# Audio tower on 8 cores: the wide products of the Grassmann matrix sorted and made twice, its pieces cast by two engines, one kept tile less, one key low part moved

## The chip, the cores and the metric

The kernel runs on the 8 cores of one Trainium2 chip. The batch of 64 is cut into 8 parts of 8, one for each core; the cores exchange nothing. The time is that of the slowest core in device microseconds, the median of 3 runs. One more execution was profiled, and each row below comes from it. Core 0 was the slowest there, and rows are of core 0 unless the group says otherwise.

## The reference, cut to what matters

```
h = conv1d(sign(x), sign(kernel)) with batch norm           # (64, 248, 64)
h = h + attention(layernorm(h))
h = h + ffn(layernorm(h))

attention, for each of 8 heads of 8 channels:
  qgr, kgr = the Q factors of qr(q) and qr(k) over the 248 tokens
  a = concat(q k^T * scale, (q k^T)^2 * riem_scale, (qgr kgr^T)^2 * grassman_scale)
  a = conv_w @ batch_norm(a) + conv_b ;  out = softmax(a) @ v ;  out @ w_proj
ffn:  H = gelu(z W1 + b1);  the one of 8 experts with the largest gate;  prob * (H Wd[e] + bd[e])
```

A square of an inner product over 8 channels is an inner product over the 36 products of pairs of channels. So the kernel builds for each token 3 tiles of such products for q, 3 for the Grassmann part g and 3 for k, and the whole mixed score of a head is one inner product of three tiles "F" (a mix of q and g tiles with the head's weights) with the three k tiles. Instead of qgr and kgr the kernel works out, from Gram matrices, a matrix M (8x8 for each batch element and head) with which g = M q has the inner products of qgr with k. Matmuls run on numbers rounded to a short form (fp32r); each factor is split into a high part (rounded) and a low part (what rounding took off), and three products high x high, high x low and low x high stand for one exact product.

## The kernel before, in words

Tokens of two batch elements lie side by side in one row of 496 columns, so a core has 4 pairs (p = 0 to 3). Each pair has 16 slots (S = 16 p + s): in a slot TensorE makes the scores of two heads for one half of one batch element (`scores`, L1097: 2 halves "o" of 9 matmuls: 3 with Fh and fkh, 3 with Fh and fkl, 3 with Fl and fkh), one projection or product of the next pair (`feature`), and turns the probabilities of two slots earlier (`turn`, L1115). VectorE finds the row maximum (`row_max`, L1906), ScalarE takes the exponentials (L1392), and so on. Each engine has its own list of instructions in an order written out by hand, and semaphores tie them.

**F tiles.** 96 tiles, numbered n, in order of head unit, half and ft. ScalarE scales the q tile into a PSUM bank (`scaled`, L1322), VectorE adds the scaled g tile (`mixed`, L1823), then the high part Fh is rounded (`high`; by ScalarE at L1467 for n = 0 to 5, by VectorE at L1812 afterwards) and the low part Fl is subtracted by GpSimd (`low`, L1612), one after another. Tiles in `KEPT` are an exception: `mixed` writes them to PSUM and VectorE itself subtracts their low part (`kept_part`, L1838). In the kernel before these are tiles 1, 3 and 5. `lows(n)` counts what GpSimd has done below tile n, and TensorE waits with it before the low x high matmuls of the tiles. During slot 0 it waits tile by tile, afterwards in threes, in slots whose number divides by 4.

**The prologue around M.** VectorE works out the matrices (`grassmann`), and writes the block matrix `spread` in two halves (`probT`, L2050), each with its `spread_ready`. TensorE waits for them in `m_products` (L1219) and makes 12 x 2 products of 64x64 by 16 columns into `M_BANK`; each product is two matmul records in the trace. Between the two halves stand 3 matmuls that only fill time (`keep_busy`, L1174). VectorE then makes from that bank "pieces" n = 0, 2, 3, 4, 5 of `mbh` (high, a cast, L2059) and `mbl` (low, a subtraction, L2061), high and low in turns; ScalarE copies piece 0 to piece 1, its twin, in both (L1514). TensorE multiplies pieces (0, 1) for `T_G1`, (2, 3) for `T_G2` and (4, 5) for `T_G3` with q (L1040), with one `keep_busy` between them; `PIECES_OF` says how many VectorE pieces each waits for. ScalarE copies the G1 result (`ga`, L1335) and squares it. VectorE multiplies G2 and G3 with it (L1862) and takes the first F tiles in this order: G2, mixed 0, mixed 1, G3, mixed 2, mixed 3, kept_part 1, mixed 4, kept_part 3, mixed 5, `low_compact` (L2067), kept_part 5, mixed 6. A second, compact set of M products (8 columns instead of 16) follows for the later pairs.

**The key tiles of the next pair.** VectorE or ScalarE make the k tiles and their high parts in slots 9 to 14, and GpSimd subtracts the low parts (`low_k`, L1635) in slots 11, 13 and 14 of pair 0, after the F tiles of that slot in slots 11 and 13, and ahead of them in slot 14 (`key_low_first`).

Of the kernel before, what the change touches and what calls it, by code (L numbers as in the profile page):

```python
# [15 lines left out]
F32 = mybir.dt.float32  # L16
# [41 lines left out]
def audio_tower(nc, x, packs, out):  # L58
# [5 lines left out]
    with ExitStack() as ctx:  # L64
# [677 lines left out]
        PIECES_OF = {T_G1: 2, T_G2: 6, T_G3: 10}  # L742
        FIRST_FREED = {5: 1, 7: 3, 9: 7}
        KEPT_FREED = {6: 1, 8: 2, 10: 3}
# [61 lines left out]
        KEPT = (1, 3, 5)  # L806
# [21 lines left out]
        with ExitStack() as st:  # L828
# [8 lines left out]
            twin_ready = sem("twin_ready")  # L837
# [5 lines left out]
            FILL_BANK = 0  # L843
            WALL_THIRDS = ((0, 348), (348, 696), (696, 2 * (E + E * C)))
# [9 lines left out]
            ka, v_raw = oT[:, 0, 0], oT[0:NT, 1, 1, PW - 4 * C:PW]  # L854

# [85 lines left out]
            with nc.Block() as block:  # L941
# [16 lines left out]
                def _(pe):  # L958
# [51 lines left out]
                    def feature(count, k, q, par):  # L1010
# [8 lines left out]
                        if q == 0 and k in (T_G1, T_G2, T_G3):  # L1019

                            pe.wait_ge(piece_ready, PIECES_OF[k])
                            pe.wait_ge(twin_ready, 2)
# [13 lines left out]
                        elif k in (T_G1, T_G2, T_G3):  # L1036
                            n = 2 * (k - T_G1)
                            for b in range(2):
                                for m in (mbh, mbl):
# [146 lines left out]
                    def prologue():  # L1186
# [25 lines left out]
                        def m_products(bank, width, columns, done, fills=0):  # L1212

                            for j in range(12):
                                if j == D // 2:
                                    keep_busy(fills, FILL_BANK)
                                pe.wait_ge(spread_ready, 1 if j < D // 2 else 2)
                                for half in range(2):
                                    mm = pe.matmul(ps[half * C:(half + 1) * C, bank, j * width:(j + 1) * width],  # L1219
                                                   spread[:, j % D].rearrange("p h i -> p (h i)"), columns,  # L1220
                                                   start=True, stop=True)
                            mm.then_inc(done, 1)
# [341 lines left out]
                def _(pool):  # L1564
# [95 lines left out]
                    def key_low_first(p, s):  # L1660

                        return p == 0 and s == NS - 2
# [542 lines left out]
```

## Time and profile before

| | us |
|---|---|
| median of 3 runs | 299.71 (299.37 to 299.73) |
| the profiled execution's own time | 299.76 |
| its span, first to last instruction, slowest core | 298.0 |
| spans of the 8 cores | 297.0 to 298.0 |
| busy: PE, DVE, ACT, POOL | 282.4, 247.3, 217.0, 204.1 |

Engines: PE is TensorE, PEld its weight loads, DVE is VectorE, ACT is ScalarE, POOL is GpSimd. Busy times say little here, since the prologue (up to about 58 us) is a chain over several engines and the slots behind it are a full TensorE. The chain of waits says which stretch is which, and the timelines of the prologue and of the end of pair 0 give the order of instructions there.

### The profile page before, as it was taken

What the parts mean: (1) busy time and instruction counts of PE and PEld (TensorE: products, weight loads), DVE (VectorE), ACT (ScalarE), POOL (GpSimd) and SP (SyncE); (2) the same over time, 40 slices, a digit from 0 to 9 for tenths busy, and PEclk for the clock granted to TensorE, in tenths of its full rate; (3) what the DMA queues carried; (4) which work ended last, traced back from release to release, by engine and by line L of the source; (5) the groups of instructions that cost most, each with busy time, mean ns of one, the idle gap of its engine ahead of it and who ended that gap; (6) DMA issues with size and microseconds to landing.
All of it is one profiled execution on the core that took longest, in us unless ns stands there. A gap on an engine that the chain in (4) does not pass through costs nothing.

```text
span 298.0 us, 6841 instructions; the slowest of 8 cores (297.0 to 298.0 us)
## 1 busy us (share of the span) xinstructions
PE 282.4 (95%) x2539; PEld 254.6 (85%) x2539; DVE 247.3 (83%) x570; ACT 217.0 (73%) x444; POOL 204.1 (68%) x248
## 2 busy tenths in 40 slices
PE   7999799799999999999999999999999998899990
PEld 2678577689989988998998999899899898699990
DVE  2666987999999997999999799999899934588875
ACT  2557757788978896886899688789688687847540
POOL 7383006599978898679997765888746742358885
PEclk9999669999999999999999999999999999999997
DMA  7833000000000000000000000000000000000002
GB/s 170 264 72 72 1 0 2 3 0 0 2 2 0 2 2 2 0 2 0 2 0 3 3 1 2 0 2 0 3 2 0 3 0 2 0 2 1 2 13 55
DMA packets 6517, 5.19 MB, mean 17 GB/s; under 512 B 4589, under 2 KB 5973, under 8 KB 6485
## 3 DMA queue, kind: packets, MB, share of 16 engines
q1 hardware_dynamic: 5753, 4.19, 5.7%
q10 hardware_dynamic: 732, 0.58, 0.7%
q8 instruction: 20, 0.33, 0.5%
q14 instruction: 12, 0.10, 0.1%
HBM read 3.24 MB, written 0.51 MB: 13 GB/s over the span
## 4 chain that ended last, share of the span: by engine, by line
PE 83%; DVE 9%; POOL 2%; ACT 2%; issue 2%; DVEq 0%
PE ps L1097 39%; PE ps L1115 9%; PE ps L1006 7%; PE ps L1130 5%; PE ps L266 3%; PE ps L1182 2%; PE ps L1034 2%; DVE fx L1823 2%; PE ps L1035 2%; POOL Fl L1612 2%; PE ps L1003 1%; PE ps L1040 1%; PE ps L1065 1%; PE ps L1073 1%; PE ps L286 1%
## 5 line engine op out<-in xcount | busy, mean ns | idle before, releaser
L1612 POOL TENSOR_TENSOR Fl<-fx,Fh 128x496 fp32r<-128x496 f32 x93 | 115.9, 1257 | 41.3 <-DVE Fh L1812 37.3
L1097 PE MATMUL ps<-fkh,Fh 128*124 128x248 f32 x384 | 71.6, 293 | 1.6 <-ACT Fh L1467 1.6
L1823 DVE SCALAR_TENSOR_TENSOR fx<-fg,mix,ps 128x496 f32<-128x496 f32 x93 | 67.0, 721 | 0.7 <-ACT ps L1322 0.7
L1097 PE MATMUL ps<-fkh,Fl 128*124 128x248 f32 x384 | 65.6, 278 | 0.5 <-POOL Fl L1612 0.5
L1322 ACT ACTIVATE ps<-fq,mix 128x496 f32<-128x496 f32 x96 | 65.2, 682 | 0.9 <-DVE fx L1823 0.6
L1097 PE MATMUL ps<-fkl,Fh 128*124 128x248 f32 x384 | 64.7, 277 | 0.0
L1812 DVE TENSOR_REDUCE Fh<-fx 128x496 fp32r<-128x496 f32 x90 | 59.5, 661 | 0.0
L1097 PEld LDWEIGHTS ps<-fkh,Fh 128*124 128x124 f32 x384 | 54.0, 186 | 3.8 <-ACT Fh L1467 2.2
L1401 ACT COPY probT<-ps 124x496 f32<-124x496 f32 x62 | 35.5, 573 | 29.1 <-PE ps L1115 28.7
L1392 ACT ACTIVATE prob<-ps,nmax 124x248 f32<-124x248 f32 x128 | 52.5, 464 | 3.8 <-DVE nmax L1906 3.4
L1097 PEld LDWEIGHTS ps<-fkh,Fl 128*124 128x124 f32 x384 | 53.2, 185 | 0.7 <-POOL Fl L1612 0.7
L1906 DVE TENSOR_REDUCE nmax<-ps 124x2 f32<-124x496 f32 x64 | 42.7, 667 | 12.8 <-PE ps L1097 12.5
L1097 PEld LDWEIGHTS ps<-fkl,Fh 128*124 128x124 f32 x384 | 52.9, 185 | 0.0
L1115 PE MATMUL ps<-masks,prob 124*124 124x124 f32 x256 | 38.0, 270 | 0.8 <-ACT probT L1401 0.8
L1115 PEld LDWEIGHTS ps<-masks,prob 124*124 124x124 f32 x256 | 28.6, 138 | 4.3 <-issue 4.3
L1595 POOL TENSOR_TENSOR fg<-fg 124x256 f32<-124x256 f32 (+2 forms) x16 | 15.3, 959 | 0.6
L1130 PE MATMUL ps<-probT,vx 124*9 124x248 f32 x256 | 15.1, 373 | 0.4 <-DVE probT L1797 0.4
L1635 POOL TENSOR_TENSOR fkl<-kx,fkh 128x496 fp32r<-128x496 f32 x12 | 14.9, 1256 | 0.1
L1006 PE MATMUL ps<-wlh,Fl 128*124 128x264 f32 (+1 forms) x64 | 13.0, 284 | 0.0
L1006 PE MATMUL ps<-wlh,Fh 128*124 128x264 f32 (+1 forms) x64 | 12.9, 282 | 0.0
L1006 PE MATMUL ps<-wll,Fh 128*124 128x264 f32 (+1 forms) x64 | 12.9, 282 | 0.0
L1762 DVE SCALAR_TENSOR_TENSOR fg<-late,pick,ps 124x512 f32<-124x512 f32 x16 | 12.0, 748 | 0.6
(260 smaller groups left out, 485.0 us busy)
## 6 DMA issues: line engine op xcount, KB each, us to landing
xt<-in_x SPq DMA_DIRECT2D x3, 224.0 KB, 7.1
late<-in_late SPq DMA_DIRECT2D x1, 644.0 KB, 10.7
oT<-in_wall SPq DMA_DIRECT2D x1, 520.0 KB, 11.2
zs<-zh SPq DMA_DIRECT2D x8, 62.0 KB, 2.1
zs<-zl SPq DMA_DIRECT2D x8, 62.0 KB, 2.1
out_dram<-h_all SPq DMA_DIRECT2D x4, 112.0 KB
wf<-in_wf SPq DMA_DIRECT2D x1, 416.0 KB, 9.0
weights<-in_weights SPq DMA_DIRECT2D x1, 256.0 KB, 7.9
```

The source lines that it names most:

```text
L1006: mm = pe.matmul(dst, hp[:, g % 2, c, at:at + NT], w_[:, c, lo:hi], start=False, stop=hp is hidh and w_ is wlh and c == 1)
L1097: mm = pe.matmul(dst, F_[:, u % 2, o, ft, b * N + t * NT:b * N + (t + 1) * NT], k_[:, par, ft, b * N:(b + 1) * N], start=n == 0, stop=n == ...
L1115: mm = pe.transpose(ps[0:NT, T_BANK, at:at + NT], prob[:, tb, o, mt * NT:(mt + 1) * NT], ident[0:NT, 0:NT])
L1130: mm = pe.matmul(ps[SLOT * j:SLOT * j + VW, O_BANK, b * N:(b + 1) * N], vx[:, par, 2 * b + mt, OG * og + j, :], probT[:, b, mt, j, :], sta ...
L1322: nc.scalar.activation(part(n), fq[:, (par + shift) % 2, ft, :], ACT.Copy, scale=mix[:, 0, ft, head:head + 1]).then_inc(part_ready, 1)
L1392: ins = nc.scalar.activation(prob[:, sp_, o, :], ps[0:NT, score_bank(S), o * N:(o + 1) * N], ACT.Exp, bias=nmax[:, sp_, o:o + 1])
L1401: nc.scalar.copy(probT[:, b, :, j:j + UH, t * NT:(t + 1) * NT], ps[0:NT, T_BANK, 0:2 * UH * NT].rearrange("p (m o n) -> p m o n", m=2, o=U ...
L1595: gp.tensor_tensor(chosen[:, k, 0:m, 0:n], chosen[:, k, 0:m, 0:n], chosen[:, k, 0:m, n:2 * n], ALU.add).then_inc(halved, 1)
L1612: gp.tensor_tensor(Fl[:, u % 2, o, ft, :], fx[:, k % 4], Fh[:, u % 2, o, ft, :].bitcast(F32), ALU.subtract).then_inc(lo_ready, 1)
L1812: return nv.tensor_reduce(dst, src.unsqueeze(2), AX.X, ALU.max)
L1823: nv.scalar_tensor_tensor(out=mixed_tile(n), in0=fg[:, (par + shift) % 2, ft, :], scalar=mix[:, 1, ft, head:head + 1], in1=part(n), op0=AL ...
L1906: nv.tensor_reduce(nmax[:, sp_], ps[0:NT, score_bank(S), 0:PW].rearrange("p (o n) -> p o n", o=UH), AX.X, ALU.max, negate=True).then_inc(n ...
```

## The change

Three parts. **M products:** those that need only the first half of `spread` (columns j = 0 to 3 and 8 to 11) come first, for `M_BANK` and for a second bank `TWIN_BANK`, then the other four j for both banks. `m_products` has no filling matmuls inside, and two of them instead of three behind it. The wait for the bank that the last constants leave stands behind `keep_busy(4)` and counts further. VectorE casts pieces 0 and 1 in one instruction for each of two batch elements and subtracts their low parts likewise (`twins`, `wide_twins`), then casts 2 and 3, subtracts 2 and 3, and subtracts 4 and 5, whose high parts ScalarE casts out of `TWIN_BANK`; ScalarE's two twin copies are gone. **Kept tiles:** `KEPT` is (3, 5), so tile 1 goes by SBUF and GpSimd as the tiles 0, 2 and 4; mixed 6 comes ahead of kept_part 5. **Key low part:** `key_low_first` holds in slot 13 too.

```diff
-        PIECES_OF = {T_G1: 2, T_G2: 6, T_G3: 10}
-        FIRST_FREED = {5: 1, 7: 3, 9: 7}
-        KEPT_FREED = {6: 1, 8: 2, 10: 3}
+        PIECES_OF = {T_G1: 3, T_G2: 8, T_G3: 10}
+        LATE_PIECES = (4, 5)
+        FIRST_FREED = {5: 1, 6: 2, 7: 3, 9: 7}
+        KEPT_FREED = {8: 1, 10: 2}
...
-        KEPT = (1, 3, 5)
+        KEPT = (3, 5)
...
+            TWIN_BANK = FIRST_BANKS[T_G3]
...
+            def wide_piece(n, bank):
+
+                return ps[:, bank, 0:24 * H].rearrange("p (j b h) -> p b h j", b=2, h=H)[:, :, :, n - 1:n - 1 + D]
+
+            def piece(m, n):
+
+                return m[:, :, n].rearrange("p b (h j) -> p b h j", h=H)
+
+            def wide_twins(b):
+
+                wide = ps[:, M_BANK, 0:24 * H].rearrange("p (j b h) -> p b h j", b=2, h=H)
+                return wide[:, b, :, 0:D].unsqueeze(1).broadcast_to([128, 2, H, D])
+
+            def twins(m, b):
+
+                return m[:, b, 0:2].rearrange("p n (h j) -> p n h j", h=H)
...
-                            pe.wait_ge(twin_ready, 2)
...
                             for b in range(2):
+                                if q == 0 and k == T_G1 and b:
+                                    pe.wait_ge(piece_ready, PIECES_OF[k] + 1)
...
-                        def m_products(bank, width, columns, done, fills=0):
-
-                            for j in range(12):
-                                if j == D // 2:
-                                    keep_busy(fills, FILL_BANK)
-                                pe.wait_ge(spread_ready, 1 if j < D // 2 else 2)
-                                for half in range(2):
...
+                        def m_products(banks, width, columns, done):
+
+                            for n, js in enumerate(((0, 1, 2, 3, 8, 9, 10, 11), (4, 5, 6, 7))):
+                                pe.wait_ge(spread_ready, n + 1)
+                                for bank in banks:
+                                    for j in js:
+                                        for half in range(2):
+                                            mm = pe.matmul(ps[half * C:(half + 1) * C, bank, j * width:(j + 1) * width],
+                                                           spread[:, j % D].rearrange("p h i -> p (h i)"), columns,
+                                                           start=True, stop=True)
+                                    if n:
+                                        mm.then_inc(done, 1)
...
-                        pe.wait_ge(rest_free, RESTS_TAKEN[R_WALL + 2])
                         keep_busy(4, FILL_BANK)
-                        m_products(M_BANK, 2 * H, ident[0:BH, 0:2 * H], wide_ready, 3)
-                        keep_busy(3, FILL_BANK)
+                        pe.wait_ge(rest_free, RESTS_TAKEN[R_Y])
+                        m_products((M_BANK, TWIN_BANK), 2 * H, ident[0:BH, 0:2 * H], wide_ready)
+                        keep_busy(2, FILL_BANK)
                         product(T_G1)
-                        keep_busy(1, FILL_BANK + 1)
+                        keep_busy(1, FILL_BANK)
                         product(T_G2)
-                        keep_busy(1, FILL_BANK + 1)
+                        pe.wait_ge(late_piece_ready, 2)
+                        keep_busy(1, TWIN_BANK)
                         product(T_G3)
...
-                        for n, (m, rows) in enumerate(((mbh, 128), (mbl, C))):
-                            act.wait_ge(piece_ready, n + 1)
-                            nc.scalar.copy(m[0:rows, :, 1], m[0:rows, :, 0].bitcast(F32)).then_inc(twin_ready, 1)
+                        act.wait_ge(wide_ready, 2)
+                        for n in LATE_PIECES:
+                            nc.scalar.copy(piece(mbh, n), wide_piece(n, TWIN_BANK)).then_inc(late_piece_ready, 1)
...
-                        return p == 0 and s == NS - 2
+                        return p == 0 and s in (NS - 3, NS - 2)
...
+                        for b in range(2):
+                            nv.tensor_copy(twins(mbh, b), wide_twins(b)).then_inc(piece_ready, 1)
+                        for b in range(2):
+                            dve.wait_ge(piece_ready, b + 1)
+                            nv.tensor_tensor(twins(mbl, b)[0:C], wide_twins(b)[0:C], twins(mbh, b)[0:C].bitcast(F32),
                                              ALU.subtract).then_inc(piece_ready, 1)
+                        high_piece(2)
+                        high_piece(3)
+                        dve.wait_ge(piece_ready, 5)
+                        low_piece(2)
+                        dve.wait_ge(piece_ready, 6)
+                        low_piece(3)
+                        for k, n in enumerate(LATE_PIECES):
+                            dve.wait_ge(late_piece_ready, k + 1)
+                            low_piece(n)
...
                         mixed(0, 3, 0)
-                        kept_part(1)
                         mixed(0, 4, 0)
                         kept_part(3)
                         mixed(0, 5, 0)
                         low_compact()
+                        mixed(0, 6, 0)
                         kept_part(5)
-                        mixed(0, 6, 0)
```

## Rows read from the trace of the kernel before

**Rows 1.** The page's first line.

```profile
span 298.0 us, 6841 instructions; the slowest of 8 cores (297.0 to 298.0 us)
```

**Rows 2.** Chain of waits, up to 90 us: start, us, what.

```profile
53.08 0.67 DVE Fl L1838
...
63.81 0.60 ACT qa L1341
...
67.25 1.02 PE ps L1097 x9
```

**Rows 3.** TensorE, 41.5 to 46.7 us: start, us, engine, line, tiles, shapes, count.

```profile
44.03 0.64 PE L1219 MATMUL ps<-masks,probT 64*64 64x16 f32 x16
...
45.48 1.11 PE L1219 MATMUL ps<-masks,probT 64*64 64x16 f32 x32
```

**Rows 4.** ScalarE, 36 to 50.6 us.

```profile
43.33 0.63 ACT L1471 CAST y_parts<-ps 1x256 fp32r<-1x256 f32 x2
```

**Rows 5.** VectorE, 36 to 50.6 us; in brackets idle time before, and its releaser.

```profile
46.64 0.29 DVE L2059 CAST mbh<-ps 128x128 fp32r<-128x128 f32 x1 [2.25 <-PE ps L1219]
46.97 0.28 DVE L2061 TENSOR_TENSOR mbl<-ps,mbh 64x128 fp32r<-64x128 f32 x1
47.17 0.27 DVE L2059 CAST mbh<-ps 128x128 fp32r<-128x128 f32 x1
...
49.23 0.66 DVE L1862 TENSOR_TENSOR fg<-ps,ga 128x496 f32<-128x496 f32 x1
```

**Rows 6.** All engines, 46 to 72 us.

```profile
48.44 0.28 PE L1040 MATMUL ps<-qs,mbh 128*128 128x248 f32 x1
...
51.41 1.25 POOL L1612 TENSOR_TENSOR Fl<-fx,Fh 128x496 fp32r<-128x496 f32 x1 [2.44 <-ACT Fh L1467]
...
53.20 0.57 ACT L1467 CAST Fh<-ps 128x496 fp32r<-128x496 f32 x1
...
55.52 0.30 DVE L2067 TENSOR_TENSOR mcl<-ps,mch 64x96 fp32r<-64x96 f32 x1
...
56.25 0.67 DVE L1838 TENSOR_TENSOR Fl<-ps,Fh 128x496 fp32r<-128x496 f32 x1 [0.42 <-ACT Fh L1467]
...
56.84 1.36 DVE L1823 SCALAR_TENSOR_TENSOR fx<-fg,mix,ps 128x496 f32<-128x496 f32 x2
...
59.34 0.67 DVE L1906 TENSOR_REDUCE nmax<-ps 124x2 f32<-124x496 f32 x1
```

**Rows 7.** VectorE, GpSimd and TensorE, 92 to 112 us, engine by engine.

```profile
95.80 0.66 DVE L1812 TENSOR_REDUCE fkh<-kx 128x496 fp32r<-128x496 f32 x1
...
102.98 0.66 DVE L1812 TENSOR_REDUCE Fh<-fx 128x496 fp32r<-128x496 f32 x1
...
109.31 0.68 DVE L1906 TENSOR_REDUCE nmax<-ps 124x2 f32<-124x496 f32 x1 [0.21 <-PE ps L1097]
...
98.33 1.26 POOL L1612 TENSOR_TENSOR Fl<-fx,Fh 128x496 fp32r<-128x496 f32 x1 [1.10 <-DVE Fh L1812]
99.55 2.48 POOL L1635 TENSOR_TENSOR fkl<-kx,fkh 128x496 fp32r<-128x496 f32 x2
...
104.77 0.50 PE L1097 MATMUL ps<-fkl,Fh 128*124 128x248 f32 x3
105.74 0.60 PE L1097 MATMUL ps<-fkh,Fl 128*124 128x248 f32 x3 [0.46 <-POOL Fl L1612]
```

**Rows 8.** All cores: span and mean granted clock.

```profile
core 5: 297.4 us, clock 0.972
```

**Rows 9.** Core 5, VectorE, 44 to 51 us.

```profile
45.05 0.29 DVE L2059 CAST mbh<-ps 128x128 fp32r<-128x128 f32 x1 [1.42 <-PE ps L1219]
...
48.59 0.67 DVE L1862 TENSOR_TENSOR fg<-ps,ga 128x496 f32<-128x496 f32 x1 [0.86 <-PE ps L1040]
```

**Rows 10.** Core 5, windows: stretch, us, busy of PE, PEld, DVE, ACT, POOL, clock, DMA, GB/s.

```profile
46.00:47.00 1.00, 0.97 (x5) 0.94 (x5) 0.93 (x5) 0.00 (x0) 1.00 (x2) 0.50 0.00 0
...
49.00:50.00 1.00, 1.00 (x24) 0.87 (x25) 1.00 (x3) 0.77 (x3) 0.00 (x0) 1.00 0.00 0
```

More of the change, by code:

```diff
@@ L836, in audio_tower @@
                 sem("mcl_ready"))
-            twin_ready = sem("twin_ready")
+            late_piece_ready = sem("late_piece_ready")
             qs_high, piece_ready = sem("qs_high"), sem("piece_ready")
@@ L1210, in gather_tops @@
                             mm.then_inc(gathered, 1)
-                        def m_products(bank, width, columns, done, fills=0):
-                            for j in range(12):
-                                if j == D // 2:
-                                    keep_busy(fills, FILL_BANK)
-                                pe.wait_ge(spread_ready, 1 if j < D // 2 else 2)
-                                for half in range(2):
[L1219 to L1222, printed above, removed]
+                        def m_products(banks, width, columns, done):
[9 more added lines that the diff above has]
+                                        mm.then_inc(done, 1)
                         front_tensor(pe, product, gather)
@@ L2054, in grassmann, with high_piece, low_piece @@
                         dve.wait_ge(wide_ready, 1)
-                        wide = ps[:, M_BANK, 0:24 * H].rearrange("p (j b h) -> p b h j", b=2, h=H)
-                        for k, n in enumerate((0, 2, 3, 4, 5)):
-                            sh = max(0, n - 1)
-                            high_part, low_part = (m[:, :, n].rearrange("p b (h j) -> p b h j", h=H) for m in (mbh, mbl))
-                            nv.tensor_copy(high_part, wide[:, :, :, sh:sh + D]).then_inc(piece_ready, 1)
-                            dve.wait_ge(piece_ready, 2 * k + 1)
-                            nv.tensor_tensor(low_part[0:C], wide[0:C, :, :, sh:sh + D], high_part[0:C].bitcast(F32),
-                                             ALU.subtract).then_inc(piece_ready, 1)
+                        def high_piece(n):
+                            nv.tensor_copy(piece(mbh, n), wide_piece(n, M_BANK)).then_inc(piece_ready, 1)
+                        def low_piece(n):
+                            nv.tensor_tensor(piece(mbl, n)[0:C], wide_piece(n, M_BANK)[0:C], piece(mbh, n)[0:C].bitcast(F32),
+                                             ALU.subtract).then_inc(piece_ready, 1)
+                        for b in range(2):
[3 more added lines that the diff above has]
+                            nv.tensor_tensor(twins(mbl, b)[0:C], wide_twins(b)[0:C], twins(mbh, b)[0:C].bitcast(F32),
+                                             ALU.subtract).then_inc(piece_ready, 1)
+                        high_piece(2)
[7 more added lines that the diff above has]
+                            low_piece(n)
                     def low_compact():
```

2 lines of the change are left out of this document (1 added, 1 removed).

## The prediction

> **What bounds the kernel now.** I read the list of cores first: 297.0 to 298.0 us of span, core 0 last [rows 1]. Then the chain of waits. From 65 us on it is TensorE almost without a break, nine score matmuls after nine, 1.02 / 9 = 0.113 us each; ahead of that it runs through VectorE and ScalarE [rows 2]. So two things can be gained: the time at which TensorE's full stretch begins, and holes within it. Within it, the list of TensorE's waits has one large one, for GpSimd at 105 us [rows 7]. The timelines then say what sets the beginning. Between 46.6 and 63 us VectorE has almost no idle time: one wait of 0.42 us for a ScalarE cast [rows 6]. The last handover is its row maxima, ScalarE's exponentials behind them and ScalarE's copy `qa` at 63.81, for which TensorE's next projection waits [rows 2]. A microsecond off VectorE's list before 59.34 [rows 6] is therefore a microsecond off the end, as long as no other engine is late.
>
> **M products.** A small record costs (1.11 - 0.64) / 16 = 0.029 us start to start, and the first 16 take 0.64 [rows 3]. Before, the bank is done at 45.48 + 1.11 = 46.59. After, `M_BANK` is done after 32 + 32 + 16 = 80 records: 44.03 + 0.64 + 64 x 0.029 = 46.53 (VectorE, idle for 2.25 before 46.64, has written the second half of `spread` by 44.4 [rows 5], long before record 65). The 32 records more take the place of the 3 fills, which last from 44.03 + 0.57 to 45.48, some 0.9 us [rows 3]. So VectorE starts at 46.6, as now; I take -0.04. `TWIN_BANK` follows 16 records later, at 47.0. The bank that it uses is free after the first of two casts, 43.33 + 0.35 [rows 4], before 44.03: this wait costs nothing; if it were late, its price would be the time beyond 44.03. For small matmuls the Trainium skill (TensorE: Matmul & The Clock Gate, section "Wait — 56ns, not 53.3ns?") gives a floor of about 25 ns start to start. By it the 80 records would be done 0.3 us earlier; the trace shows 29, and that is used.
>
> **Pieces.** Ten VectorE instructions before, ten after, of 128 elements a row as now. A subtraction right behind its own cast starts 0.33 after it; an instruction that waits for nothing starts 0.20 after the one before [rows 5]. Before, five pairs take 49.23 - 46.64 = 2.59. After, with casts ahead of subtractions, every step is 0.20: subtractions of 0 and 1 end at 46.60 + 3 x 0.20 + 0.28 = 47.5, those of 2 and 3 at 48.3, the last at 48.7. ScalarE's two casts out of the second bank, at most 0.63 / 2 = 0.32 each by its casts of 256 elements [rows 4], are done by 47.7, before VectorE asks at 48.2. That looks like 0.55 saved, but G2 is what VectorE needs next, and G2 now waits for 8 pieces (48.3) where it waited for 6 (48.27 by the same pattern). Four matmuls start at 48.44 [rows 6], and the result is there 0.33 + 0.28 later, at 49.06. So VectorE's G2 product moves from 49.23 to about 49.10: **-0.13**. Bounds: +0.2 (steps of 0.25 instead of 0.20) to -0.2.
>
> **Tile 1 no longer kept.** VectorE loses one subtraction, at 53.08; the next instruction starts 0.58 later: **-0.58** [rows 2]. `kept_part(3)` now needs ScalarE's cast of tile 3, 53.20 - 0.13 + 0.57 = 53.64, and starts at 53.67 instead of 53.59: **+0.08**. `low_compact`, at 55.52, comes 0.63 earlier, at 54.89, and mixed 6 can follow at 55.12. It waits for GpSimd's low parts 0, 1 and 2: 51.41 - 0.13 + 3 x 1.25 = 55.03 [rows 6], just in time. Mixed 6 then fills the hole ahead of `kept_part(5)` (55.52 + 0.23 to 56.25): **-0.50** [rows 6]. Mixed 7, at 56.84 + 0.64 = 57.48 before, comes at 57.48 - 0.13 - 0.58 + 0.08 - 0.50 = 56.35, which is -1.13, and the row maximum at 59.34 likewise. If GpSimd's three subtractions come late by x, x is lost. What is late next? GpSimd's low part of tile 4 is done at 55.03 + 1.25 = 56.3, and slot 0's scores end some 0.9 us behind that, at 57.2. The row maximum wants them at 58.2, so 1.0 us of cover is left. Low part 2 comes 0.5 later to TensorE than now, within that cover. Range of this part: 0.6 (the deletion alone) to 1.3.
>
> **Key low part.** GpSimd idles 1.10 before 98.33, its two key subtractions stand at 99.55, and TensorE later waits for the third F tile behind them: its matmuls start at 105.74, and behind the three of 104.77 they could at 105.11: 0.63 [rows 7]. The key's high part is ready at 95.80 + 0.66 = 96.46, so one subtraction of 1.25 fits into the hole. The F tile of 98.33 then starts at 98.47, the next two at 100.9 and 102.2, and the third no longer waits for GpSimd but for VectorE's cast, 102.98 + 0.66: it runs 103.7 to 104.95, before 105.11. **-0.6**. VectorE is behind in this stretch and catches TensorE only at 109.31 [rows 7], but no wait of TensorE on it stands between, so I let the gain through; bounds 0 and 0.63. All these times move with the first gain, since VectorE is led by TensorE's scores there.
>
> **Clock.** Core 5 shows what a lost clock costs at this place. In a prologue 1.6 us ahead of core 0's, its granted clock stood at 0.50 (1.2 GHz) between 46 and 47 us, and at 1.00 again from 49 on [rows 10]. Before that TensorE had done the 48 small records, with fills between and behind. From the first cast to the G2 product it took 48.59 - 45.05 = 3.54 where core 0 took 2.59 [rows 5, 9], so **0.95**. It still ended 0.6 ahead of core 0 [rows 1, 8]. After the change TensorE runs 96 small records in one block of 2.8 us, and nothing wide stands inside. I expect most cores to lose the clock somewhere around G1 and G2. But a core whose full clock came early has also an early prologue, and the last core is the one whose clock came last; there the fall, if any, meets only G2: 4 matmuls at half the rate, 0.21 instead of some 0.11 us, about 0.4. I take half of it: **+0.2**, bounds 0 and 0.95. The same page of the Trainium skill says (section "What's actually happening") that the default state is throttled and activity releases it; by that rule the change risks the clock at each core, which is the third rival.
>
> **Sum.** -0.13 - 0.58 + 0.08 - 0.50 - 0.6 + 0.2 = -1.53 us against the profiled execution's own 299.76 (span 298.0 and 1.8 around it), which gives 298.23; the median of the runs, 299.71, lies 0.05 lower. **298.2 us.** Its own range is 297.8 to 298.7.
>
> **Rivals.** *(1) The gain at 105 us doesn't pass.* For it: VectorE is full until 109.31 and can't itself go faster [rows 7]; against it: TensorE has three score banks in hand. 298.23 + 0.6 = 298.8. *(2) Fall at the last core with its whole price.* For it: core 5; against it: that core had its small block at the worst place. 298.23 + 0.75 = 299.0. *(3) The other side: the clock stays at 1.2 GHz into the slots.* The unbroken small block, then waits for pieces and a second small block, give TensorE little wide work until the first scores. If it then takes slots 1 and 2 at half rate, 36 score matmuls at 0.21 instead of 0.113 cost 3.4 us, less the 1.0 of cover, and 0.4 for G2: 298.23 - 0.2 + 2.8 = 300.8. It decides once the clock is still down when slot 1 begins, near 57 us; a loss that ends before slot 1 is covered. Against it: core 5 had its clock back by 49 us. *(4) The change doesn't do what it says:* GpSimd with one tile more (1.25 us) hands over late, so mixed 6 and slot 0 wait, and the 0.5 hole and part of the 0.58 only move to another place, with nothing at 105 us. 299.4.
>
> **Chances.** Forecast 0.55, (1) 0.14, (2) 0.13, (3) 0.11, (4) 0.07. A measurement of this kernel tells about 0.2% (0.6 us) from no change. Faster: the forecast, (1) and nearly all of (2), 0.81; the same: what is left of (2) and most of (4), 0.08; slower: (3), 0.11. The range takes in the first three and part of (4), and below it the bounds of the pieces and of the clock: 297.6 to 299.4.
>
> **What would show it.** VectorE's G2 product no more than 0.2 us earlier, though the pieces end 0.5 earlier; mixed 6 right behind `low_compact` with no idle time, and the first row maximum 1.1 us earlier than 59.34 relative to the first small record (44.03); no idle time of TensorE for GpSimd near 104 us; granted clock 0.50 on several cores between 46 and 50 us, ended before 57. The prediction is wrong if G2's matmuls stay where they are and VectorE waits for them, if `M_BANK` is done later than 2.6 us behind the first small record, or if the wait at 105 us reappears within the next two slots.

## The result, and the profile after

Over 22 runs of each kernel on one chip the changed kernel takes 299.0 us (298.25 to 300.02) and the kernel before 299.73 (299.35 to 300.15). The ratio is 0.9979, with a 95% interval of 0.9970 to 0.9988. It is faster by 0.6 to 0.7 us, where 1.5 had been forecast. Executions in which the cores of one die ran some per cent longer at a lower clock are left out of the ratios and counts here and below. The profiled execution took 298.84 us. Its page begins:

```profile
span 297.0 us, 6929 instructions; the slowest of 8 cores (295.0 to 297.0 us)
## 1 busy us (share of the span) xinstructions
PE 281.2 (95%) x2583; PEld 256.2 (86%) x2583; DVE 246.4 (83%) x569; ACT 216.6 (73%) x444; POOL 205.6 (69%) x249
```

The span of the slowest core fell by 1.0 [rows 1]. The list of cores says more (span, mean granted TensorE clock):

```profile
core 0: 297.0 us, clock 0.969
...
core 3: 296.0 us, clock 0.973
core 4: 295.0 us, clock 0.977
...
core 7: 296.2 us, clock 0.974
```

Seven cores end between 295.0 and 296.2, one at 297.0. I therefore read two cores: core 3, which kept its clock from 41.3 us on, and core 0, which didn't.

**Core 3 does what the sum said.** VectorE's timeline on core 3 of the changed kernel (start, us, line, tiles, shapes, count; in brackets idle time before, and its releaser):

```profile
46.25 0.49 DVE L2088 CAST mbh<-ps 128x128 fp32r<-128x128 f32 x2 [2.18 <-PE ps L1239]
46.65 0.47 DVE L2091 TENSOR_TENSOR mbl<-ps,mbh 64x128 fp32r<-64x128 f32 x2
...
48.74 0.68 DVE L1884 TENSOR_TENSOR fg<-ps,ga 128x496 f32<-128x496 f32 x1 [0.42 <-PE ps L1060]
...
54.57 0.32 DVE L2106 TENSOR_TENSOR mcl<-ps,mch 64x96 fp32r<-64x96 f32 x1
54.80 0.72 DVE L1845 SCALAR_TENSOR_TENSOR fx<-fg,mix,ps 128x496 f32<-128x496 f32 x1
55.44 0.66 DVE L1860 TENSOR_TENSOR Fl<-ps,Fh 128x496 fp32r<-128x496 f32 x1
...
57.88 0.66 DVE L1928 TENSOR_REDUCE nmax<-ps 124x2 f32<-124x496 f32 x1
```

Here is TensorE on the same core, with the one block that the first cast waits for, and the projection that takes up `qa`:

```profile
43.69 2.98 PE L1239 MATMUL ps<-masks,probT 64*64 64x16 f32 x96
...
62.99 0.50 PE L1052 MATMUL ps<-zs,whi 128*128 128x496 f32 x1
```

The first cast starts 46.25 - 43.69 = 2.56 behind the first small record, where it was 46.64 - 44.03 = 2.61 [rows 3, 5]. The G2 product follows 2.49 behind the cast (2.59 before), with 0.42 of idle time for TensorE's matmuls: G2 is what VectorE needs, not the pieces. Mixed 6 stands right behind `low_compact`, at 54.80, and the late hole is gone. The first row maximum comes 14.19 behind the first small record; before, it was 59.34 - 44.03 = 15.31 [rows 3, 6]. That is -1.12 (11.63 from first cast to row maximum, where it was 12.70).

The wait at 105 us is gone too. GpSimd and then TensorE on core 3:

```profile
95.72 1.26 POOL L1657 TENSOR_TENSOR fkl<-kx,fkh 128x496 fp32r<-128x496 f32 x1
96.94 1.25 POOL L1634 TENSOR_TENSOR Fl<-fx,Fh 128x496 fp32r<-128x496 f32 x1
98.16 1.26 POOL L1657 TENSOR_TENSOR fkl<-kx,fkh 128x496 fp32r<-128x496 f32 x1
...
102.53 0.39 PE L1052 MATMUL ps<-zs,whi 128*128 128x496 f32 x1
...
105.14 0.51 PE L1117 MATMUL ps<-fkh,Fl 128*124 128x248 f32 x3
105.50 0.38 PE L1052 MATMUL ps<-zs,whi 128*128 128x496 f32 x1
```

The two key subtractions no longer stand together, and no matmul in this stretch has a bracket with GpSimd in it, as the one at 105.74 had before [rows 7]. The two projections are 2.97 apart; before they were 3.66 apart (103.98 to 107.64). That is -0.69.

**Core 0 lost its clock twice.** Windows of core 0 (stretch, us, busy time of PE, PEld, DVE, ACT, POOL with counts, granted clock, DMA share, GB/s):

```profile
46.00:47.00 1.00, 1.00 (x15) 0.84 (x12) 1.00 (x6) 0.43 (x2) 1.00 (x2) 0.80 0.00 0
47.00:48.00 1.00, 1.00 (x6) 0.97 (x5) 0.99 (x6) 0.00 (x0) 1.00 (x2) 0.50 0.00 0
...
50.00:52.00 2.00, 2.00 (x52) 1.85 (x52) 1.97 (x5) 1.74 (x4) 0.59 (x1) 1.00 0.04 8
52.00:54.00 2.00, 1.40 (x7) 1.11 (x8) 2.00 (x4) 1.79 (x4) 2.00 (x3) 0.86 0.00 0
54.00:56.00 2.00, 2.00 (x8) 1.76 (x8) 2.00 (x4) 1.86 (x5) 2.00 (x2) 0.50 0.00 0
```

From 46.6 to 50.0 and from 53.4 to 56.8 us TensorE's granted clock was 0.50, that is 1.2 GHz. What that cost stands in VectorE's and TensorE's rows of core 0:

```profile
45.93 0.49 DVE L2088 CAST mbh<-ps 128x128 fp32r<-128x128 f32 x2 [1.46 <-PE ps L1239]
...
49.38 0.67 DVE L1884 TENSOR_TENSOR fg<-ps,ga 128x496 f32<-128x496 f32 x1 [1.39 <-PE ps L1060]
...
58.51 0.67 DVE L1928 TENSOR_REDUCE nmax<-ps 124x2 f32<-124x496 f32 x1
...
64.23 0.39 PE L1052 MATMUL ps<-zs,whi 128*128 128x496 f32 x1
```

From cast to G2 it takes 3.45 instead of 2.49, and from row maximum to projection 5.72 instead of 62.99 - 57.88 = 5.11. So core 0 gave back 0.96 + 0.61 us. Cores 1, 4 and 6 fell as well (cast to G2 3.18, 3.12 and 3.05). They had begun their small block 0.8 to 1.2 us ahead of core 0 and didn't end last.

### The profile page after: what moved, and what is told of

Its sections match the earlier page's. It is cut to its first block, busy times and chain, and to the rows that moved or that the text cites. A ratio compares the mean times of both kernels' runs of the same rounds, so it can differ in the third digit from the quotient of the medians.

```text
span 296.0 us, 6929 instructions; the slowest of 8 cores (295.0 to 297.0 us)
## 1 busy us (share of the span) xinstructions
PE 281.7 (95%) x2583; PEld 255.0 (86%) x2583; DVE 246.2 (83%) x569; ACT 216.5 (73%) x444; POOL 205.3 (69%) x249
## 4 chain that ended last, share of the span: by engine, by line
PE 91%; DVE 5%; ACT 2%; issue 1%; DVEq 0%
PE ps L1117 44%; PE ps L1135 10%; PE ps L1025 7%; PE ps L1150 5%; PE ps L266 3%; PE ps L1202 2%; PE ps L1052 2%; PE ps L1053 2%; PE ps L1060 2%; PE ps L1022 1%; PE ps L1085 1%; PE ps L1093 1%; PE ps L1239 1%; PE ps L286 1%; PE ps L330 1%
## 5 line engine op out<-in xcount | busy, mean ns | idle before, releaser
L1845 DVE SCALAR_TENSOR_TENSOR fx<-fg,mix,ps 128x496 f32<-128x496 f32 x94 | 67.7, 721 | 0.7 <-ACT ps L1344 0.7
```

The source lines that it names most:

```text
L1845: nv.scalar_tensor_tensor(out=mixed_tile(n), in0=fg[:, (par + shift) % 2, ft, :], scalar=mix[:, 1, ft, head:head + 1], in1=part(n), op0=AL ...
```

## The experiments

Theory A: the two parts behind the pieces (kept tile, key low part) are worth 1.6 us, and the M products and pieces take part of it back, by a granted clock that falls at the slowest of eight cores. Theory B, the rival: part of the gain at 59 or 105 us doesn't pass to the end, whatever the clock does. In all of them "before" is the kernel before on the same chip (299.6 to 300.0 us from one chip and batch to the next).

**The two parts behind the pieces, together and singly.** `kept_key` is the kernel before with

```
-        KEPT = (1, 3, 5)
+        KEPT = (3, 5)
...
-                        return p == 0 and s == NS - 2
+                        return p == 0 and s in (NS - 3, NS - 2)
...
-                        kept_part(1)
...
+                        mixed(0, 6, 0)
                         kept_part(5)
-                        mixed(0, 6, 0)
```

and with `FIRST_FREED` and `KEPT_FREED` as the change has them. `kept_only` leaves out the `return` line's change, and `key_only` has that alone.

> Only the kept tile and the key low part are changed; M products, pieces and fills are as before. Theory A: every core gains 1.06 us (row maximum) and 0.65 us (wait at 105 us) and the clocks stay as in the kernel before, so 299.7 - 1.7 = 298.0 us, faster than the changed kernel (299.0) by 1 us. Rival B (M part carries some of the gain, and GpSimd's additional tile costs): 299.0 us or more.

> The kernel before with only the kept tile changed (tile 1 by GpSimd, mixed 6 ahead of kept_part 5). Row maximum 1.0 us earlier behind the G2 product (9.1 instead of 10.1 us), the wait at 105 us as before: 299.7 - 1.0 = 298.7 us. If the gain were not passed on: 299.5 or more.

> The kernel before with only the key low part of slot 13 moved ahead. TensorE's wait for GpSimd near 105 us gone, nothing else: 299.7 - 0.65 = 299.1 us. If VectorE, full in that stretch, took the gain back: 299.6 or more.

Measured: `kept_key` 298.12 us, ratio 0.9939 (0.9924 to 0.9954); `kept_only` 299.02, 0.9964 (0.9951 to 0.9977); `key_only` 299.16, 0.9976 (0.9965 to 0.9987). From ratio and 299.9 us that is -1.8, -1.1 and -0.7: each gain passes to the end in full, and they add. Theory B falls, and with it rivals (1) and (4) of the prediction. It also follows that the changed kernel without its M products and pieces is some 0.9 us faster.

**The M products and pieces alone.** `m_only` is the changed kernel with the edits of `kept_key` taken back.

> Only the M products and the pieces are changed. Theory A: a core that keeps its clock gains 0.1 us, one that loses it at the G products loses 0.6 to 1.0 us, and one that loses it again in slot 0 somewhat more; some core of eight does in most executions: 300.2 us, 0.2 to 1.2 us slower than before. The prediction's own step (last core hardly touched): 299.8 us, no change.

Measured: 300.63 us, ratio 1.0021 (1.0008 to 1.0034): slower than before. Its cores that keep the clock do 2.55 and 2.49 for the two steps, as core 3 above, so the work itself is 0.16 cheaper. Two cores of the profiled execution, 0 and 2, lost the clock until 57.4 us. Their mean clock is 0.957, and they reach the row maximum 10.2 behind G2 instead of 10.13, and the projection 5.81 behind that instead of 5.11. But neither of them ended last: core 4 did, at 298.2 us with a mean clock of 0.978, and in only 2 of the 11 executions is the slowest core one of those at 0.957. The larger part of the loss is another: its executions spent 2.0 to 3.0 us outside the slowest core's span (median 2.35), where the kernel before always spends 1.75 to 1.86 (median 1.80). That is some 0.5 us; the slowest spans themselves are only 0.3 longer (298.2 against 297.9 in `before_again`). I come back to that below.

**The changed kernel once more.**

> The changed kernel again, for a second set of executions. Theory A: the median core at 295.9 us of span, the slowest at 296 to 298; in about half of the executions a core with a mean clock below 0.962, and those 1 to 1.5 us longer than the others. If the profiled execution is such a one: its slowest core lost the clock behind the M products for 10 us instead of 3.4 or 6.8 us, and its scores of slot 0 run at 1.2 GHz until slot 0 holds up VectorE's first row maximum or ScalarE behind it.

Measured: 299.49 us, ratio 0.9984 (0.9969 to 0.9998). Its profiled execution shows the bad case. The list of cores:

```profile
core 6: 295.7 us, clock 0.973
core 7: 297.9 us, clock 0.958
```

Windows of core 7 in it:

```profile
47.00:48.00 1.00, 1.00 (x7) 0.72 (x6) 1.00 (x6) 0.36 (x1) 1.00 (x2) 0.77 0.00 0
48.00:49.00 1.00, 1.00 (x5) 1.00 (x6) 0.14 (x1) 0.97 (x3) 0.81 (x1) 0.50 0.00 0
...
52.00:54.00 2.00, 2.00 (x21) 1.80 (x20) 1.99 (x4) 1.79 (x5) 2.00 (x3) 0.50 0.03 8
54.00:56.00 2.00, 2.00 (x10) 1.91 (x9) 2.00 (x5) 1.85 (x4) 1.93 (x2) 0.50 0.00 0
56.00:58.00 2.00, 2.00 (x10) 1.82 (x10) 2.00 (x4) 1.95 (x4) 0.29 (x1) 0.55 0.01 4
58.00:60.00 2.00, 2.00 (x17) 1.88 (x16) 1.02 (x3) 0.04 (x1) 0.97 (x1) 1.00 0.00 0
```

TensorE stays at 1.2 GHz from 47.5 to 57.8 us, through G1 to G3, the second small block and the first scores. VectorE and TensorE on core 7:

```profile
46.08 0.49 DVE L2088 CAST mbh<-ps 128x128 fp32r<-128x128 f32 x2 [1.84 <-PE ps L1239]
...
49.05 0.68 DVE L1884 TENSOR_TENSOR fg<-ps,ga 128x496 f32<-128x496 f32 x1 [0.91 <-PE ps L1060]
...
59.24 0.68 DVE L1928 TENSOR_REDUCE nmax<-ps 124x2 f32<-124x496 f32 x1 [0.98 <-PE ps L1117]
...
65.06 0.39 PE L1052 MATMUL ps<-zs,whi 128*128 128x496 f32 x1
```

The bracket before the row maximum names the new bound: 0.98 us of VectorE's time waits for TensorE's scores. Against core 3 above the three steps are 2.97, 10.19 and 5.82 long instead of 2.49, 9.14 and 5.11: +0.48, +1.05 and +0.71, together 2.2 us. (In `m_only` the same fall cost its core 0 0.5, 0.07 and 0.7, together 1.3: there the row maximum comes 1.0 later anyway. With tile 1 no longer kept, that cover is gone.) Core 6 of the same execution, whose small block began at 43.55 as core 7's did at 43.52, has its projection at 62.85.

I put the 34 executions of this kernel together, 22 of the first measurement and 12 here. In 16 of them at least one core has a mean clock below 0.962; their median is 299.84 us and that of their slowest spans 297.6. The 18 others have 298.79 and 296.7. In 88 executions of the kernel before no core is below 0.969. Seen by core, the 18 with 0.958 have a median span of 297.5, those at 0.973 to 0.975 one of 295.8 to 296.0. In the traces all five cores with a mean clock of 0.956 to 0.958 (two here, two in `m_only`, one in `m_plus1` below) are such as stayed at 1.2 GHz from 47 until past 57 us.

**Breaking the block of small matmuls with wide fills.** `fills_inside` is the changed kernel with

```
                             for n, js in enumerate(((0, 1, 2, 3, 8, 9, 10, 11), (4, 5, 6, 7))):
+                                if n:
+                                    keep_busy(3, FILL_BANK)
                                 pe.wait_ge(spread_ready, n + 1)
...
-                        keep_busy(2, FILL_BANK)
+                        keep_busy(3, FILL_BANK)
                         product(T_G1)
```

and `after_pad` has only `keep_busy(3, FILL_BANK)` in place of each of the two single fills behind the second small block.

> The changed kernel with the 3 filling matmuls between the two groups of M products, and 3 instead of 2 behind them. M_BANK is done 0.6 us later on every core. Theory A: far fewer cores lose the clock at the G products, the slowest core lies 0.6 to 0.8 us above the median core, and the time is 298.0 + 0.6 = 298.6 us, no slower than the changed kernel without fills. Rival B: 0.6 us later everywhere and nothing back, 299.6 us.

> The changed kernel with 4 filling matmuls more behind the compact M products, where TensorE idles anyway. It looks at two things. First, the time outside the span of the slowest core, which is 1.8 us in the kernel before and 1.8 to 3.0 us in the changed one: if it hangs on how long TensorE's list is (where the last piece of code falls), it is 1.8 here in each execution. Second, the fall of the clock in slot 0: with more wide work ahead of it fewer cores fall there. Theory A: 298.6 us (0.3 from the first, 0.1 from the second). Rival: nothing changes, 299.0.

Measured: `fills_inside` 300.92 us, ratio 1.0033 (1.0018 to 1.0048). The expectation missed, by more than 2 us and in sign. TensorE, then VectorE, on its core 1 (the window of the first view ends at 47 us, so its third line counts 21 of the 32 records):

```profile
43.54 2.04 PE L1241 MATMUL ps<-masks,probT 64*64 64x16 f32 x64
45.51 0.95 PE L1194 MATMUL ps<-zs,whi 128*128 128x496 f32 x3
46.39 0.81 PE L1241 MATMUL ps<-masks,probT 64*64 64x16 f32 x21
...
47.08 0.49 DVE L2090 CAST mbh<-ps 128x128 fp32r<-128x128 f32 x2 [2.97 <-PE ps L1241]
...
50.95 0.67 DVE L1886 TENSOR_TENSOR fg<-ps,ga 128x496 f32<-128x496 f32 x1 [1.81 <-PE ps L1060]
```

The first cast moves from 2.55 to 3.54 behind the first record, with the fills now ahead of the records that it waits for. All eight cores lost the clock, and cast to G2 takes 3.83 to 4.49. Three wide matmuls between 64 small ones and 32 small ones don't keep the clock. `after_pad` gave 299.44 us, 0.9986 (0.9964 to 1.0008): fills that come after the fall don't help either. It took 297.8 to 298.8 in six executions without a core below 0.962, and 300.1 to 300.5 in the six that had one. Between the two medians, 300.3 and 297.9, lie 2.4 us. That is more than in the changed kernel (1.05), and so are the slowest spans with such a core: 298.3 against 297.6. That the four fills more, at 1.2 GHz, make up the difference is likely but not traced.

**The sorted block without its second copy.** `one_bank` is `kept_key` with all pieces cast by VectorE from the one bank, casts ahead of subtractions and the two equal tiles cast from one broadcast read. `short_block` adds the changed kernel's order of the products, so that the 48 records stand in one piece, and `short_block2` has two fills fewer ahead of them:

```
-                            for j in range(12):
+                            for j in (0, 1, 2, 3, 8, 9, 10, 11, 4, 5, 6, 7):
...
-                        m_products(M_BANK, 2 * H, ident[0:BH, 0:2 * H], wide_ready, 3)
+                        m_products(M_BANK, 2 * H, ident[0:BH, 0:2 * H], wide_ready)
...
-                        keep_busy(4, FILL_BANK)
+                        keep_busy(2, FILL_BANK)
```

> Kept tile and key low part as changed; the casts of the pieces sorted as in the change, but all on VectorE out of one bank, with M products and fills in the order of the kernel before (48 small records, 3 fills among them). Theory A: clocks as in the kernel before, VectorE's G2 product 0.1 us earlier behind the first cast, 298.0 us, within 0.2 us of the kernel with the M part left as it was (298.1). Rival B (sorting the casts itself is what loses): 298.6 us or more.

> The same with the M products sorted by half, no fills among them and 3 behind: 48 small records in one block of 1.4 us instead of 96. M_BANK is done 0.9 to 1.0 us earlier. Theory A, in which it is the length of the block of small matmuls (and what stands around it) that costs the clock: few cores lose it, 298.0 - 0.9 = 297.1 us. Rival C (any block without fills inside costs the clock): 298.0 us or more, with cores at mean clocks below 0.966.

> The same with 2 instead of 4 fills ahead of the M products: cores whose clock came late start them up to 0.4 us earlier, cores that wait for VectorE gain nothing. Theory A: 296.8 us if the clock holds. Rival C: 297.5 us or more, since less wide work stands ahead of the block.

Measured, in this order: 297.99 us, ratio 0.9944 (0.9931 to 0.9957); 297.27, 0.9925 (0.9912 to 0.9937); 297.18, 0.9913 (0.9899 to 0.9928). Casts ahead of subtractions alone bring G2 0.1 us earlier behind the first cast in the trace (2.49 where `kept_key` has 2.59); the times don't resolve it (ratio 0.9944 against 0.9939). A short block in one piece is worth 0.7 us (297.99 to 297.27 on the same chip). TensorE, then VectorE, on core 1 of `short_block2` measured again:

```profile
43.45 1.57 PE L1236 MATMUL ps<-masks,probT 64*64 64x16 f32 x48
...
45.07 0.49 DVE L2080 CAST mbh<-ps 128x128 fp32r<-128x128 f32 x2 [0.86 <-PE ps L1236]
```

First record to first cast is 1.62 here, 0.93 less than in the changed kernel, and up to 1.83 on cores that begin the block before VectorE has written the second half of `spread`. And of the 40 cores in five profiled executions with such a block (the two kernels here and the three below) nine lost the clock before 50 us; of the 16 cores of the changed kernel ten did, and of the 56 cores of all seven profiled executions with the 96 records in one block 32.

**What is left of the clock.** On four of eight cores of `short_block2` the clock falls near 51 us instead. `short_block3` is `short_block2` with the second small block behind the first mixed product, two fills ahead of it and three behind, in place of two behind; `short_block4` is `short_block2` with `keep_busy(3, COMPACT_BANK)` ahead of that block and nothing else (the fills behind the first block are as they were).

> The kernel with the short block of M products, 2 fills ahead, and with 3 fills more around the second, compact set of M products, which stands behind the first mixed tile. The cores that lost the clock near 51 us keep it, and slot 0 and 1 are no longer 0.4 us late on them: 296.8 us against 297.2 without these fills. If the fills delay TensorE's first scores instead: 297.4 or more.

> The same kernel as in the earlier look at two fills ahead of the M products (kept tile and key low part as changed, 48 small records in one block sorted by half, pieces all on VectorE); it stands here so that the next kernel is compared on the same chip. 297.2 us against 299.7 before. If the gain hangs on the chip or the day rather than on the kernel, it comes out above 297.8.

> As short_block2_again, but three wide fills ahead of the 32 small records of the second block and two fewer behind the first: TensorE's work of small records is broken once more. Theory: the granted clock that some cores lose near 51 us is lost because little but small records went through TensorE there; with three wide fills in that place no core has 0.50 between 50 and 57 us, row maximum to second projection is 5.1 on all cores instead of up to 5.6 to 5.8, and the time is 296.8 to 296.9. Rival: those falls are covered (the last core is not the one that falls), so the time stays 297.2. Other side: the fills delay the compact products and the first low scores by 0.6 us, 297.6.

Measured: `short_block3` 297.82 us, 0.9937 (0.9918 to 0.9957), a miss: four cores still fall near 51 us, and on these the row maximum comes 9.5 behind G2, where `short_block2` has 9.14 on the cores that fell. The delayed products are no longer covered there. `short_block2_again` 297.5, 0.9919 (0.9905 to 0.9932), and `short_block4` 297.08, 0.9915 (0.9890 to 0.9941). The clock behind 50 us does as expected. Windows of core 1, first of `short_block2_again`:

```profile
51.00:52.00 1.00, 0.44 (x2) 0.44 (x3) 1.00 (x2) 0.95 (x2) 1.00 (x1) 0.74 0.00 0
52.00:53.00 1.00, 1.00 (x6) 0.91 (x6) 0.99 (x3) 1.00 (x4) 1.00 (x2) 0.50 0.00 0
```

and of `short_block4`:

```profile
51.00:52.00 1.00, 1.00 (x9) 0.93 (x8) 0.99 (x3) 0.96 (x4) 1.00 (x2) 1.00 0.00 0
52.00:53.00 1.00, 1.00 (x9) 0.86 (x7) 1.00 (x2) 1.00 (x3) 1.00 (x1) 1.00 0.00 0
```

No core of `short_block4` has the low clock after 50 us; four of its eight lost it before. But the gain, 0.1 us by the ratios, lies within the intervals. By the ratios both beat the kernel before by 2.4 to 2.6 us and the changed kernel by about 2.

**Time outside the slowest span.** From each execution's time I take the span of its slowest core. In the kernel before 1.75 to 1.86 us are left, always. In 24 of the 34 executions of the changed kernel it is over 1.95, up to 3.06, median 2.11; in `m_only` it is over 1.95 in all 11. No view of the trace shows it. `after_plus1` and `m_plus1` are the changed kernel and `m_only` with `keep_busy(2, FILL_BANK)` for the last `keep_busy(1, FILL_BANK)`, two records more in TensorE's list at 52 us. `m_tail1` is `m_only` with one fill behind the last expert matmul.

> The changed kernel with one more wide fill behind the second mixed product, so that TensorE's list is two records longer and nothing else changes; the fill falls into time in which TensorE waits. Theory A: the 0.3 to 1.2 us that the changed kernel takes outside its slowest core's span beyond the 1.8 of the kernel before hang on the length or the place of TensorE's instructions; then the time outside the span is 1.8 to 1.9 in nearly every execution, as in the kernel with four fills more, and the time is 299.2 (298.6 with the clock kept, 299.9 with it lost on one core). Theory B: they come from somewhere else in the changed order and are as before that edit: 1.8 to 3.0, mean 2.2, time 299.2 to 299.5. Either way the slowest spans stay 296.6 (all clocks kept) or 297.6 (one core at a mean clock of 0.958).

> The kernel with the M products and pieces alone changed took 2.0 to 3.0 us outside its slowest core's span in each of 11 executions, where the kernel before takes 1.8. Here one wide fill more stands behind the second mixed product, two records in TensorE's list. Theory: the excess hangs on the length or the place of TensorE's instructions; then all executions stay between 1.75 and 1.95, and the time falls from 300.6 to about 300.0. Rival: it comes from the changed order itself; then most executions are above 2.0, time 300.6.

> The same kernel with the one fill put behind the last expert matmul instead, so that TensorE's list is two records longer at its very end and every other instruction stands where it stood. If the length of the list decides, the time outside the span is 1.75 to 1.95 here as in m_plus1 and the time about 300.0. If the place of what follows the fill decides, it stays at 2.0 to 3.0 and 300.6, and m_plus1 alone is mended.

Measured: `after_plus1` 298.52 us, ratio 0.9953 (0.9937 to 0.9970), with 1.79 to 1.92 outside in its four executions. `m_plus1` 300.41, 1.0012 (0.9988 to 1.0036), with 1.76 to 1.98 in nine; its time fell by less than expected, since five of the nine had a core below 0.962. `m_tail1` 300.44, 1.0024 (1.0012 to 1.0035), with 1.8 twice and 2.04 to 2.66 in five. So the excess hangs on the place of what comes behind the fill in TensorE's list, not on the length of the list. What it is about the place, these runs don't tell. `after_pad`, with eight records more, still had 2.08 and 2.7 in two of its twelve.

**Which cores fall.** On each of the 56 cores with the 96 records in one block (the changed kernel twice, `after_pad`, `after_plus1`, `m_only`, `m_plus1`, `m_tail1`) take the distance from the return of the full clock to the first small record. Cores 6 and 7 of `after_again` began that block at 43.55 and 43.52. Their windows, first core 6:

```profile
40.00:41.00 1.00, 1.00 (x4) 0.76 (x3) 0.86 (x7) 0.05 (x1) 0.00 (x0) 0.52 0.00 0
```

and core 7:

```profile
40.00:41.00 1.00, 1.00 (x4) 0.67 (x3) 0.86 (x7) 0.21 (x1) 0.00 (x0) 0.64 0.00 0
```

A mean of 0.52 in this microsecond puts the return at 40.96, one of 0.64 at 40.72; the distances are 2.6 and 2.8. Core 6 kept its clock, core 7 lost it. So it is with all of them: the 32 cores with more than 2.79 us fell, the 24 with less kept their clock. The five that lay nearest above (2.80 to 2.83) are the five that stayed down past 57 us; the other 27 had the clock back by 51.5. With 48 records the line lies near 3.7 us: of the 88 cores with 48, in one piece or in two with fills between, the 13 above it fell and the 75 below didn't. This sorts runs that were made for another purpose; no run moves the distance alone.

## Why the prediction missed

**M products: right.** -0.04 was taken, and 2.61 became 2.55 or 2.56. The records' 0.029 us start to start and the free second bank held.

**Pieces: right.** The sum's -0.13 holds the -0.04 already, since it is counted from a first cast at 46.60: 0.09 of it is the pieces'. 2.59 became 2.49, and from the first small record to G2 5.20 became 5.05, which is -0.15. The claim that G2, not the pieces, leads VectorE shows in its 0.42 us of idle time, and the trace of `one_bank` confirms the small size.

**Tile no longer kept: right.** From the cast to the first row maximum 12.70 became 11.63. Less the 0.10 of the pieces that leaves 0.97, against 1.00 in the sum. The cover of 1.0 us for slot 0 was enough wherever the clock was up: these cores have no wait of VectorE ahead of the row maximum.

**Key low part: right.** -0.6 was taken; 0.69 went at the place and 0.7 at the end (`key_only`). The range's lower bound of 0, and rival (1), weren't needed.

Without the M products and pieces the sum would have been -1.6, that is 298.2; `kept_key` took 298.12. What remains is the term of the M products, pieces and clock together: -0.13 + 0.2, about +0.07. It measured 299.36 (all 34 executions) - 298.12 = +1.2 us: +0.8 in the slowest core's span (297.15 against 296.35) and +0.3 outside it (2.11 against 1.79; medians don't add exactly). The 18 executions in which no core is below 0.962 still take 298.79, 0.7 more than `kept_key`: 0.3 of that is in the slowest span (296.65), from shorter falls such as core 0's, and 0.5 outside it (2.25). So the long falls, 1.05 us in 16 of 34 executions, account for about half of the 1.2.

**Clock: the step that failed.** The fall itself was foreseen, and so was its number: four cores of eight in one profiled execution and six in the other. What failed is "the last core is the one whose clock came last; there the fall, if any, meets only G2", and with it the +0.2. The cores whose clock came last did keep it: in both profiled executions of the changed kernel all five with a return at 40.9 us or later. But they weren't the last to end. Core 7 of `after_again` had its clock back at 40.7 us, fell at 47.5, and lost at G2 what the prediction had reckoned for such a late fall (0.48, where it had about 0.4). Then it stayed down for 10 us, through the second small block and the first scores, lost 1.05 + 0.71 more, and so became the last.

The price was at hand in rival (3): scores at half rate less the cover. It measured 2.2 with G2's share, where the rival had 2.8 and put the loss in slots 1 and 2; the clock was back at 57.8, before the first scores of slot 0 were done. But I gave it 0.11 as one event for the whole kernel, not a chance for each core: 18 of 272 cores were at 0.958, which times eight is 0.53, and 16 of 34 executions had one (0.47). Such a core makes these 1.05 longer than the others and not 2.2: without its loss it would have ended near 297.5 - 2.2 = 295.3, well ahead of the 296.65 that is the slowest span elsewhere. And I argued the rival away by core 5, which "had its clock back by 49 us". [Rows 10] end at 50. In the windows behind them the clock of that core is down again, in the kernel before:

```profile
52.00:54.00 2.00, 1.42 (x6) 1.33 (x7) 2.00 (x4) 1.56 (x4) 1.25 (x1) 0.59 0.00 0
54.00:56.00 2.00, 2.00 (x10) 1.82 (x9) 1.58 (x4) 1.95 (x4) 1.24 (x1) 0.56 0.00 0
```

It cost nothing there (row maximum 10.13 behind G2, projection 5.11 behind that), since slot 0 was late anyway. In `kept_key`, whose slot 0 comes 1.0 us earlier, a core (core 2 of the profiled execution) with the same second fall has 5.57 instead of 5.11. So a clock that is down as late as 56 us was to be read from the trace of the kernel before, and so was the fact that the second part of the change takes away what covered it. That the fall would also last, on cores in the middle of the field, was not: both cores that fell in a trace of the kernel before were early ones, with the return at 38.7 and 38.8.

The Trainium skill (TensorE: Matmul & The Clock Gate, section "What's actually happening") says that the moment at which the clock changes isn't tied to the kernel's start and differs from run to run. The traces agree as far as they show it: on the 16 cores of the two profiled executions the full clock came anywhere between 38.7 and 42.0 us, on core 7 at 42.0 in one and at 40.7 in the other. So whether a core falls, and for how long, changes from execution to execution with the distance shown above, and one trace of one core doesn't settle it.

Rival (2), a fall at the last core with its whole price, gave 299.0, and that is the median. The profiled execution looks like that rival: core 0 is last and paid 0.96 at G2, where 0.95 was read from core 5 [rows 5, 9]. But its second fall took 0.61 more in slot 0, and `after_again` shows it is one of several cases, so the agreement of the time is partly chance.

**Outside the span: not in the sum at all.** "1.8 around it" was carried over as a constant. It is one in the kernel before, but not in the changed kernel, where it adds 0.3.

**What was to show it.** The four signs on VectorE and at 105 us came as listed. "Granted clock 0.50 on several cores between 46 and 50 us, ended before 57" came on ten of 16 cores, and its end failed on cores 3 and 7 of `after_again`, where it came at 57.4 and 57.8. The conditions under which the prediction called itself wrong had none on the clock of the slowest core; that was the one needed.

## What to carry to other kernels

On eight cores a risk that hits each core by chance is priced by the slowest: multiply the chance per core by eight before you call it small, and look at all cores' windows, not at the one on the page. Read a core that lost its clock to the end of the stretch, not to the first recovery. And before you count a gain, ask which other wait the old slack was covering. A second copy of small work that buys an engine 0.1 us isn't worth a block twice as long on TensorE. First try the same order with half the block: here that gave some 1.8 us more than the change did. And take the time outside the slowest span apart from the time inside it, as an edit can move either.

## What the runs showed of the hardware

- Records of 64x64 by 16 columns at 0.029 us start to start keep TensorE's row at 100% busy, and yet the granted clock fell from 1.00 to 0.50 during or right behind 96 of them on 10 of the changed kernel's 16 profiled cores, and on 32 of 56 in all kernels with this block. With 48 in one piece nine of 40 fell at this place, with 48 in two pieces and three wide fills between them four of 48, and with 64, three wide fills and 32 more eight of eight.
- Which cores fell went with the distance from the return of the full clock to the first small record: more than 2.79 us with 96 records in one piece, more than 3.7 us with 48, on 144 cores without an exception.
- Of the 32 cores that fell behind 96 records, 27 had the clock back between 48.7 and 51.5 us (0.5 to 1.3 us lost at G2), and the five with 2.80 to 2.83 us only between 57.3 and 57.8 (2.2 us lost in all in the changed kernel, 1.3 in `m_only`). Seven of the 27 lost it once more near 53 us.
- The time outside the slowest core's span was 1.75 to 1.86 us in every execution of the kernel before, and 1.78 to 3.06 in the changed kernel. One wide matmul more in the middle of TensorE's list brought it back to 1.76 to 1.98 (13 executions of two kernels); one at the end didn't. The cause is open.
